# Gates spread by TensorE, 15 zero products, single-pace VectorE steps and redrawn orders in a gated cross-attention and FFN kernel

**Profiler page.** The page is one execution under the profiler, slowest core; times in us unless marked ns, Lnnn a source line. Parts: engine busy times, 40 slices in busy tenths (PEclk is TensorE's granted clock), DMA queues, the critical chain, the costliest instruction groups (busy, mean ns, idle before and its releaser), DMA issues.

```text
span 128.4 us, 2510 instructions
## 1 busy us (share of the span) xinstructions
PE 120.5 (94%) x846; PEld 103.4 (81%) x846; DVE 92.7 (72%) x209; ACT 90.6 (71%) x142; POOL 86.9 (68%) x68
## 2 busy tenths in 40 slices
PE   6969999999998999999999999999997999999970
PEld 4748879989987998988999798999895984446850
DVE  2174899998999966993999954682864947777650
ACT  3199998999399999419799782597935839765000
POOL 3259642899579999999993999996599508800000
PEclk9999999999999999999999999999999999999999
DMA  3996299979991999267400330073000000000055
GB/s 77 378 307 176 80 397 302 163 114 158 354 358 63 176 169 147 54 205 256 162 5 0 65 121 0 5 224 105 0 0 5 3 0 0 0 0 0 0 165 167
DMA packets 33924, 15.93 MB, mean 124 GB/s; under 512 B 25716, under 2 KB 32632, under 8 KB 33912
## 3 DMA queue, kind: packets, MB, share of 16 engines
q1 hardware_dynamic: 33912, 15.77, 46.2%
HBM read 14.72 MB, written 1.05 MB: 123 GB/s over the span
## 4 chain that ended last, share of the span: by engine, by line
PE 66%; DVE 19%; ACT 9%; issue 3%; DVEq 0%; ACTq 0%
PE pv L755 16%; PE pv L759 8%; PE ring L724 7%; PE scores L779 7%; PE ring L795 5%; PE scores L737 5%; PE scores L741 5%; PE scores L742 5%; PE pv L801 4%; DVE sp L617 3%; DVE pT_lo L599 3%; DVE cr L607 3%; DVE wg L645 2%; ACT bias L506 2%; DVE cTl_a L599 2%
## 5 line engine op out<-in xcount | busy, mean ns | idle before, releaser
L599 DVE TENSOR_TENSOR pT_lo<-ring,pT_hi 128x512 fp32r<-128x512 f32 (+1 forms) x32 | 18.2, 582 | 8.2 <-ACT pT_hi L480 8.2
L480 ACT ACTIVATE pT_hi<-ring 128x512 fp32r<-128x512 f32 (+1 forms) x32 | 15.5, 507 | 11.4 <-PE ring L724 7.8
L422 POOL TENSOR_TENSOR chl_a<-cn,chl_a 128x1024 fp32r<-128x1024 f32 x8 | 19.2, 2399 | 6.4 <-ACT chl_a L495 6.4
L755 PE MATMUL pv<-chl_a,pT_hi 128*128 128x256 f32 x128 | 18.5, 287 | 0.6 <-DVE xs L640 0.6
L617 DVE CUSTOM_DVE_ANT_0 sp<-scores,bias 128x1024 f32<-128x1024 f32 (+1 forms) x16 | 15.7, 983 | 2.9 <-PE scores L742 1.8
L755 PEld LDWEIGHTS pv<-chl_a,pT_hi 128*128 128x128 f32 x128 | 16.4, 189 | 1.1 <-DVE xs L640 0.8
L422 POOL TENSOR_TENSOR chl_b<-cn,chl_b 128x1024 fp32r<-128x1024 f32 (+1 forms) x8 | 13.1, 1637 | 5.2 <-ACT chl_b L495 4.8
L724 PE MATMUL ring<-ident,sp 128*128 128x128 f32 (+1 forms) x104 | 15.7, 273 | 0.8 <-DVE pT_lo L599 0.8
L515 ACT ACTIVATE sp<-sp,nb,sc 128x1601 f32<-128x1601 f32 x8 | 13.8, 1725 | 1.6 <-DVE nb L624 1.6
L436 POOL TENSOR_TENSOR ws<-ws,wg 128x1024 f32<-128x1024 f32 x6 | 14.3, 2386 | 0.6 <-DVE wg L645 0.6
L437 POOL TENSOR_TENSOR wq<-ws,wg 128x1024 bf16<-128x1024 f32 x6 | 14.3, 2386 | 0.5
(11 more groups left out here) (78 smaller groups left out, 277.7 us busy)
## 6 DMA issues: line engine op xcount, KB each, us to landing
cn<-in_ctx_dram SPq DMA_DIRECT2D x12, 512.0 KB, 5.3
cb<-in_ctx_dram SPq DMA_DIRECT2D x16, 192.0 KB, 4.2
ws<-in_L_ffn_w_gating_dram SPq DMA_DIRECT2D x4, 512.0 KB, 5.4
ws<-in_L_ffn_w_linear_dram SPq DMA_DIRECT2D x2, 512.0 KB, 3.8
out_dram<-xs SPq DMA_DIRECT2D x8, 128.0 KB, 1.8
mrow<-in_mask_BxS_bk_dram SPq DMA_DIRECT2D x4, 200.1 KB, 5.8
xs<-in_x_dram SPq DMA_DIRECT2D x1, 512.0 KB, 6.3
cn<-in_ctx_dram SPq DMA_DIRECT2D x4, 65.0 KB
```

The costliest lines, as they stand in the source:

```text
L422: nc.gpsimd.tensor_tensor(chl(b, g)[0:parts, :, D:2 * D], cn[0:parts, t0:t1, :], chl(b, g)[0:parts, :, 0:D].bitcast(f32), ALU.subtract).th ...
L480: nc.scalar.activation(dst, bank_view(f, size), ACT.Copy, scale=-FOLD if f[0] == "X" else 1.0).then_inc(hi_ready, 1)
L599: nc.vector.tensor_tensor(dst, bank_view(f, size), hi.bitcast(f32), ALU.subtract).then_inc(freed, 1)
L755: nc.tensor.matmul(pv[:, 0:D], pT_hi[0:parts, t, :], ctx[0:parts, t - t0, D * part:D * (part + 1)], start=(t == 0 and part == 0), stop=False)
```

**Timings so far.**

| | before |
|---|---|
| time, median of 3 runs | 129.25 us (128.34 to 129.93) |
| profiled execution, time | 130.21 us |
| profiled execution, span | 128.4 us |
| TensorE busy | 120.5 us (94%) |
| VectorE busy | 92.7 us (72%) |
| ScalarE busy | 90.6 us (71%) |
| GpSimd busy | 86.9 us (68%) |
| DMA, mean over the span | 124 GB/s |

**Reference program.**

```python
def reference(x, ctx_2048, mask_BxS2_bk0, g_xattn, g_ffn, L0_ffn_w_gating, L0_ffn_w_linear):
    # x (4, 256, 256), ctx (4, 1601, 256), w_gating (2, 256, 1024), w_linear (1024, 256)
    x = x + tanh(g_xattn[0]) * xattn(layernorm(x), ctx_2048, mask_BxS2_bk0)
    x = x + tanh(g_ffn[0]) * ffn(layernorm(x), L0_ffn_w_gating, L0_ffn_w_linear)
    return x

def xattn(h, memory, mask):              # float32
    scores = einsum('bsd,bmd->bsm', h, memory) / sqrt(256)
    scores = where(mask[:, None, :], scores, -1e30)
    out = einsum('bsm,bmd->bsd', softmax(scores), memory)
    return where(any(mask, axis=-1)[:, None, None], out, 0)

def ffn(h, w_gating, w_linear):          # operands in float8 e4m3, results in bfloat16
    gate = gelu(h @ w_gating[0])
    return (gate * (h @ w_gating[1])) @ w_linear
```

**Modification.** The two gates are loaded as one row of two numbers by ScalarE's queue at its start, where the sync queue broadcast each to 128 partitions later on; a TensorE product with a column of ones spreads them, and ScalarE takes the tanh from PSUM. TensorE makes 15 zero products where it made 22. Two operations of VectorE take another form: the addition of epsilon becomes a tensor-tensor operation, and the maximum of the weight grid one with a scalar and two tensors. The row bound becomes a step of its own (P). The weighted sum of a tile takes its groups in any order. All six lists of steps are new.

```diff
-    WARM = 22
+    WARM = 15
...
     SP_ORDER = steps("""
-        x0 c0:0 x1 c0:2 c0:3 c0:1 m0 m1 x2 c1:0 g x3 c1:2 c1:1 w0 c1:3 b2 w1 c2:0 m3 c2:1 w2 m2 b3 c2:3 w3 c2:2
-        c3:1 w4 c3:3 c3:0 w5 c3:2 o3 o1 o2 o4 o5 o0 o6 o7""")
+        c0:1 x0 c0:2 c0:3 c0:0 x1 m0 x2 c1:1 x3 c1:3 c1:0 c1:2 m1 w0 b2 c2:0 w1 m3 w2 c2:1 m2 c2:3 b3 c2:2
+        w3 c3:0 c3:3 c3:1 c3:2 w4 w5 o0 o2 o3 o4 o1 o5 o6 o7""")
...
     PE_ORDER = steps("""
-        X0 C0:1 C0:0 C0:4 C0:6 C0:5 S0:0 X1 C0:3 C0:2 S0:3 S0:2 S0:1 C1:1 C1:0 X2 S1:0 S1:1 S1:3 T0:1 T0:0 C1:3
...
+        C0:2 C0:3 X0 C0:4 C0:5 C0:6 S0:1 C0:0 C0:1 X1 S0:2 S0:0 C1:3 S0:3 C1:2 X2 S1:1 S1:0 C1:1 C1:0 S1:2
...
-        H11 H12 H13 H14 H15 Y0 Y1 Y2 Y3 Y4 Y5 Y6 Y7""")
+        H4 H5 N3 H6 H7 H8 H9 H10 H11 Y0 H12 H13 H14 H15 Y1 Y2 Y3 Y4 Y5 Y6 Y7""")
...
+    def weighing(j):
+        return [s[2] for s in PE_ORDER if s[0] == "V" and s[1] == j]
...
-            def load_gates():
-                for i, g in enumerate((g_xattn, g_ffn)):
-                    sp_eng.dma_start(graw[:, i:i + 1], g.rearrange("(a b) -> a b", a=1).broadcast_to([P, 1])).then_inc(g_in, 16)
...
-                actor.wait_ge(g_in, 32)
-                nc.scalar.activation(tg[:], graw[:], ACT.Tanh).then_inc(tg_ready, 1)
+                actor.wait_ge(g_spread, 1)
+                nc.scalar.activation(tg[:], pv[:, 0:2], ACT.Tanh).then_inc(tg_ready, 1)
...
+            for i, g in enumerate((g_xattn, g_ffn)):
+                actor.dma_start(graw[:, i:i + 1], g.rearrange("(a b) -> a b", a=1)).then_inc(g_in, 16)
...
-                nc.vector.tensor_scalar(eps_[:, tiles[0]:tiles[-1] + 1], mv_[:, tiles[0]:tiles[-1] + 1, 1], EPS, None,
-                                        ALU.add).then_inc(var, 1)
+                nc.vector.tensor_tensor(eps_[:, tiles[0]:tiles[-1] + 1], mv_[:, tiles[0]:tiles[-1] + 1, 1],
+                                        eps[:, 0:len(tiles)], ALU.add).then_inc(var, 1)
...
+            def row_bound(j):
+                dve.wait_ge(sc_ready, pool_f[("F", xpart(j))])
+                dve.wait_ge(masked, masked_by(j))
+                nc.vector.tensor_scalar(nb[:, j:j + 1], mx[:, j, 0:1], mx[:, j, 1:2], nsc[:, j:j + 1],
+                                        ALU.max, ALU.mult).then_inc(nb_ready, 1)
...
-                nc.vector.tensor_scalar(wg[:, :], wg[:, :], GRID_MIN * 2.0 ** 20, None, ALU.max).then_inc(wg_ready, 1)
+                nc.vector.scalar_tensor_tensor(out=wg[:, :], in0=wg[:, :], scalar=GRID_MIN * 2.0 ** 20, in1=wg[:, :],
+                                               op0=ALU.max, op1=ALU.max).then_inc(wg_ready, 1)
...
             def weigh(j, g):
                 b = j // QT
-                if g == 0 and j >= 1:
-                    pe.wait_ge(pv_used, dve_a[("A", j - 1)])
+                first, last_g = weighing(j)[0], weighing(j)[-1]
+                if g == first:
+                    if j == 0:
+                        pe.wait_ge(tg_ready, 1)
+                    else:
+                        pe.wait_ge(pv_used, dve_a[("A", j - 1)])
...
             for _ in range(WARM):
                 nc.tensor.matmul(pv[:, 0:BANK // 2], warm[:, 0:P], warm[:, :], start=True, stop=True)
+            pe.wait_ge(ones_ready, 1)
+            pe.wait_ge(g_in, 32)
+            nc.tensor.matmul(pv[:, 0:2], ones[:, :], graw[:, :], start=True, stop=True).then_inc(g_spread, 1)
```

More of the change, by code:

```diff
@@ L76, in gated_cross_attention_ffn @@
     SP_ORDER = steps("""
-        x0 c0:0 x1 c0:2 c0:3 c0:1 m0 m1 x2 c1:0 g x3 c1:2 c1:1 w0 c1:3 b2 w1 c2:0 m3 c2:1 w2 m2 b3 c2:3 w3 c2:2
-        c3:1 w4 c3:3 c3:0 w5 c3:2 o3 o1 o2 o4 o5 o0 o6 o7""")
+        c0:1 x0 c0:2 c0:3 c0:0 x1 m0 x2 c1:1 x3 c1:3 c1:0 c1:2 m1 w0 b2 c2:0 w1 m3 w2 c2:1 m2 c2:3 b3 c2:2
+        w3 c3:0 c3:3 c3:1 c3:2 w4 w5 o0 o2 o3 o4 o1 o5 o6 o7""")
     ACT_ORDER = steps("""
-        K0 X0 R0:0 C0:1 C0:0 K1 R0:2 C0:6 C0:4 C0:5 R0:1 X1 C0:3 C0:2 B0 K2 R0:3 C1:1 X2 C1:0 E0 R1:1 T0:1 T0:0
@@ L81, in gated_cross_attention_ffn @@
[L81 to L85, removed]
-    DVE_ORDER = steps("""
[L87 to L92, removed]
+        R0:1 K0 C0:2 C0:3 X0 R0:3 R0:2 C0:4 C0:5 C0:6 R0:0 C0:0 K1 C0:1 X1 B0 K2 C1:3 R1:1 X2 C1:2 E0 C1:1 J
@@ new lines, in gated_cross_attention_ffn @@
+        C1:0 T0:0 T0:3 K3 R1:0 C1:6 C1:5 W0 T0:2 T0:1 C1:4 E1 B1 T1:2 T1:3 D2:1 T1:1 K4 T1:0 W1 R1:3 E2 X3
+        D2:2 T2:1 D2:0 R2:0 T2:0 R2:1 B2 R1:2 C2:6 T2:2 T2:3 E3 L1 X4 L0 T3:3 T3:0 D3:1 T3:1 T3:2 R2:3 E4
+        D3:0 R2:2 T4:2 W2 T4:0 T4:3 D3:2 B3 R3:1 C3:6 T4:1 N0 R3:0 E5 T5:0 W3 T5:3 T5:2 L2 T5:1 L3 E6 N1
+        R3:2 T6:3 T6:2 W4 R3:3 E7 T6:1 T6:0 H0 T7:2 T7:3 T7:1 T7:0 L4 H1 W5 L5 L6 H2 N2 H3 L7 H4 H5 N3 H6 H7
+        H8 H9 H10 H11 H12 H13 H14 H15""")
+    DVE_ORDER = steps("""
+        G0 C0:2 C0:3 X0 C0:4 C0:5 G1 C0:6 C0:0 C0:1 X1 G2 M0:0 C1:3 M0:1 P0 X2 C1:2 G3 C1:1 C1:0 T0:0 T0:3
+        M1:0 M1:1 C1:6 P1 C1:5 W0 T0:2 T0:1 G4 C1:4 O0 A0 D2:1 T1:3 T1:2 U0 M2:0 M2:1 P2 T1:1 D2:0 D2:2 M3:1
+        T1:0 X3 O1 O2 A1 T2:0 M3:0 T2:1 W1 U1 T2:3 C2:6 P3 T2:2 M4:0 X4 A2 M4:1 T3:3 D3:1 T3:0 P4 D3:0 T3:2
+        M5:0 T3:1 D3:2 O3 T4:2 T4:0 M5:1 T4:3 A3 W2 U2 P5 M6:0 C3:6 U3 M6:1 P6 O4 T4:1 T5:0 W3 A4 T5:3 O5
+        T5:1 U4 T5:2 M7:0 M7:1 P7 T6:2 T6:3 W4 A5 T6:1 U5 T6:0 T7:2 O6 A6 T7:3 O7 T7:1 U6 T7:0 H0 H1 W5 A7
+        U7 H2 H3 H4 H5 H6 H7 H8 H9 H10 H11 H12 H13 Y0 H14 Y1 H15 Y2 Y3 Y4 Y5 Y6 Y7""")
@@ L93, in gated_cross_attention_ffn @@
     POOL_ORDER = steps("""
-        F0 Z0:0 Z0:2 Z0:1 Z0:3 F1 Z1:1 Z1:0 F2 F3 I0 D2:0 I1 D2:2 D2:1 Q0 Z2:1 Z1:3 Z1:2 I2 D3:0 Z2:0 D3:1 Q1 Q2
-        Z2:3 Z2:2 D3:2 Q3 F4 I3 Z3:1 Q4 Z3:0 Z3:3 Z3:2 Q5 I4 Q6 Q7 I5""")
+        Z0:1 Z0:2 Z0:3 F0 Z0:0 F1 Z1:1 Z1:0 F2 I0 D2:1 Z1:3 F4 Q0 D2:2 F3 D2:0 Z2:0 Z1:2 Q1 Z2:1 I1 D3:1
+        Z2:3 D3:0 Z2:2 D3:2 I2 Q2 Z3:0 Q3 I3 Q4 Z3:2 Z3:3 Z3:1 Q5 I4 Q6 Q7 I5""")
     PE_ORDER = steps("""
-        X0 C0:1 C0:0 C0:4 C0:6 C0:5 S0:0 X1 C0:3 C0:2 S0:3 S0:2 S0:1 C1:1 C1:0 X2 S1:0 S1:1 S1:3 T0:1 T0:0 C1:3
@@ L98, in gated_cross_attention_ffn @@
[L98 to L102, removed]
@@ L103, in gated_cross_attention_ffn @@
-        H11 H12 H13 H14 H15 Y0 Y1 Y2 Y3 Y4 Y5 Y6 Y7""")
+        C0:2 C0:3 X0 C0:4 C0:5 C0:6 S0:1 C0:0 C0:1 X1 S0:2 S0:0 C1:3 S0:3 C1:2 X2 S1:1 S1:0 C1:1 C1:0 S1:2
+        T0:0 S1:3 T0:3 C1:5 V0:0 C1:6 T0:2 S2:0 V0:3 T0:1 C1:4 S2:1 V0:2 V0:1 T1:2 S2:3 T1:3 T1:1 S2:2 V1:2
+        X3 T1:0 V1:3 S3:0 S3:2 S3:3 V1:1 T2:1 V1:0 T2:0 T2:2 S3:1 V2:0 V2:1 T2:3 C2:6 S4:1 S4:0 V2:3 S4:3 X4
+        S4:2 T3:3 T3:1 V2:2 S5:0 T3:0 S5:1 T3:2 V3:3 V3:0 S5:2 V3:2 T4:0 T4:2 T4:3 S5:3 V3:1 S6:0 S6:1 N0
+        T4:1 C3:6 V4:2 S6:2 S6:3 V4:0 T5:0 V4:3 S7:0 V4:1 T5:3 T5:2 T5:1 S7:1 S7:3 S7:2 N1 V5:2 T6:3 V5:3
@@ L105, in counted @@
+        T6:2 T6:1 V5:1 V5:0 T6:0 H0 V6:3 V6:2 V6:0 T7:2 V6:1 T7:3 T7:1 T7:0 H1 V7:2 V7:1 V7:3 V7:0 N2 H2 H3
+        H4 H5 N3 H6 H7 H8 H9 H10 H11 Y0 H12 H13 H14 H15 Y1 Y2 Y3 Y4 Y5 Y6 Y7""")
     def counted(order, letters):
@@ L115, in gated_cross_attention_ffn @@
     dve_m, dve_o, dve_a, dve_u = (counted(DVE_ORDER, c) for c in "MOAU")
-    dve_nb = {s: n + 1 for n, s in enumerate(s for s in DVE_ORDER if s[0] == "M" and s[2] == 1)}
+    dve_p = counted(DVE_ORDER, "P")
     dve_w, dve_h, dve_y = (counted(DVE_ORDER, c) for c in "WHY")
@@ L181, in gated_cross_attention_ffn @@
         neg = sb("neg", [P, 1], f32)
-        graw = sb("graw", [P, 2], f32)
+        eps = sb("eps", [P, QT], f32)
+        graw = sb("graw", [1, 2], f32)
+        ones = sb("ones", [1, P], f32)
         tg = sb("tg", [P, 2], f32)
@@ L219, in gated_cross_attention_ffn @@
         dve_link = sem("dve_link")
+        ones_ready = sem("ones_ready")
+        g_spread = sem("g_spread")
         tg_ready = sem("tg_ready")
@@ L387, in _ @@
                     load_w(s[1])
-                elif s[0] == "g":
-                    load_gates()
                 elif s[0] == "o":
@@ L513, in exp @@
                 actor.wait_ge(sc_ready, pool_f[("F", xpart(j))])
-                actor.wait_ge(nb_ready, dve_nb[("M", j, 1)])
+                actor.wait_ge(nb_ready, dve_p[("P", j)])
                 nc.scalar.activation(sp[:, j % 2, 0:K], sp[:, j % 2, 0:K], ACT.Exp, bias=nb[:, j:j + 1],
@@ L638, in add_attention @@
                 dve.wait_ge(fo_ready, dve_o[("O", j)])
-                dve.wait_ge(weighed, pe_weigh[("V", j, NG - 1)])
+                dve.wait_ge(weighed, pe_weigh[("V", j, weighing(j)[-1])])
                 nc.vector.scalar_tensor_tensor(out=xs[:, j, :], in0=pv[:, 0:D], scalar=fo[:, j:j + 1],
@@ L657, in _ @@
             nc.vector.memset(warm[:], 0.0).then_inc(warm_ready, 1)
+            link(nc.vector.memset(eps[:], EPS))
             nc.vector.memset(cn[64:96, NF, :], 0.0).then_inc(pad_zero, 1)
             nc.vector.memset(neg[:], -NEG).then_inc(neg_ready, 1)
+            nc.vector.memset(ones[:], 1.0).then_inc(ones_ready, 1)
             for s in DVE_ORDER:
@@ L669, in _ @@
                     mask_max(s[1], s[2])
+                elif s[0] == "P":
+                    row_bound(s[1])
```

(4 more changed lines are left out.)

**Predicted.** The prediction took TensorE to bound the kernel where most of the change acts. From 129.25 us it took 1.2 (start), 0.4 (orders) and 0.3 (VectorE), giving 127.35, said as 127.3 us, within 125.0 to 129.8.

**After the run.** New time over old: 1.0273, so slower.

The change makes the kernel slower: 133.06 us (median of 4 runs, 132.26 to 133.39) where the kernel before takes 129.59 us beside it; the ratio is 1.0273, with a 95% interval of 1.0182 to 1.0363. That it is slower is clear of the noise; whether by more than 2% is not.

What follows compares the result with a forecast made beforehand.

Steps and rivals of the forecast that it cites:

- at single pace I estimate about 1.2 us for the wide one and 0.2 us for the narrow one, so VectorE gets back about 2 us: VectorE, 20 to 40 us: the 2.05 us maximum and 1.51 us addition shorten at single pace, giving back about 2 us.
- TensorE has no idle time between 20 and 40 us, so what VectorE gains there counts at most 0.3 us.: 20 to 40 us: TensorE is busy 20.00 of 20.00 us, so VectorE's regained time counts at most 0.3 us.
- The gain is at the start: Kernel start: 15 zero products instead of 22 end about 1.5 us earlier, freeing the first real product; counted 1.2 us.
- The slow pace may last into real work.: TensorE's start: with fewer zero products, their half pace (221 ns each) may continue into real products; no separate size.
- Orders, 0.4 us: 40 to 100 us: free group order and redrawn orders may close some of TensorE's 1.5 us idle; counted 0.4 us.
- The strongest way to slower: Low clock through the first 6 us of real products plus TensorE gaps from new orders: 3 us, 132.3 us; slower 0.10.

**Why the prediction was wrong.**

The prediction was 127.3 us, within 125.0 to 129.8; the time is 133.06 us.

**Main cause.** The new forms of the two VectorE operations make VectorE late, and the delay reaches TensorE. The addition of epsilon on one column now waits for GpSimd's running subtraction, where it had not waited before; the maximum of the weight grid meets the same wait in either form and then works some 0.53 us longer each time. With both put back, and all else of the change kept, the kernel takes 125.99 us where it took 133.06 us; with both put into the kernel before, and nothing else but the column of epsilons that the addition reads, it takes 134.25 us, 5.6 us more than the 128.64 us beside it. Put alone into the kernel of 125.99 us, the new addition costs 4.0 us and the new maximum 2.3 us.

**The step that failed: "at single pace I estimate about 1.2 us for the wide one and 0.2 us for the narrow one, so VectorE gets back about 2 us".** I took the long cases of before, an addition of epsilon on two columns (1.51 us) and a maximum of the weight grid (2.05 us), as waits that the new forms would end, and gave the new forms their bare work. With the new forms as the only change these same two steps took 1.50 and 2.59 us: no wait ended. The bare work I had right: the shortest are 1.21 us (wide) and 0.16 us (narrow). But the wide one had needed only 0.68 us in its old form, so each of the six lost some 0.53 us, which the sum left out. In both forms it ended a fixed time after the GpSimd operation that it met: 0.55 us in the old one, 1.08 us in the new.

The narrow addition lost more. What I left out is that the new form has a second tensor input in SBUF: ten of the 13 work on a single column, and in the old form these took 0.15 us even while GpSimd subtracted (from 7.80 us, beside a subtraction from 7.79 us that took 2.36 us); in the new form the same step took 2.34 us and ended with the subtraction. In the kernel after six of these ten were held until GpSimd's operation ended, for 0.24 to 2.27 us; with the old forms and the same orders all ten took 0.15 us. The additions on two columns took as long in either form (1.18 and 1.06 us, 1.09 and 1.07 us). So the change ended no wait and brought it to one-column additions that had been free of it. All 19 operations together take 23.8 us in the kernel after where they took 10.4 us before; 4.0 us of the difference stay with the old forms, mostly because under the new orders the old maximum waits longer for GpSimd (10.5 us for six, 7.0 us before).

It is not the operation as such. VectorE's other tensor-tensor subtractions, with one input in PSUM and one in SBUF, keep their time in the kernel after through all of GpSimd's work:

```profile
L602 DVE TENSOR_TENSOR pT_lo<-ring,pT_hi x32: 243/680/693, 22.8 to 106.1; 128x512 fp32r<-128x512 f32 x24, 65x128 fp32r<-65x128 f32 x8
```

The longest of 32 took 693 ns (the columns are the least, the median and the most in ns), while GpSimd was busy 69% of the span.

The Trainium skill, "SBUF — State Buffer", section "Who interferes with whom", states this rule: a VectorE instruction with two SBUF inputs contends with a GpSimd instruction that reads SBUF, as one in a two-port mode does, while one with at most one SBUF input outside those modes does not. The traces agree, with 2.34 us against 0.15 us for the one-column addition and 693 ns at most for the subtraction from PSUM. By that rule both new forms, with two SBUF inputs, contend with GpSimd's subtractions, so neither could end a wait.

**TensorE has no idle time between 20 and 40 us, so what VectorE gains there counts at most 0.3 us.** That bounds a gain and says nothing on a loss: in the kernel after one addition held for 2.27 us made the row maximum behind it late, and TensorE, which needed the bank that the maximum frees, stood idle for 2.03 us. Soon after this gap its granted clock was 0.50 from 41 to 44 us, the 1.2 GHz level, and its 288-column products followed each other every 0.24 us, where in the kernel with the two old forms, at a granted clock of 1.00 (2.4 GHz), it was 0.13 us. This seems to cost some tenths where it happens: with the maximum alone put back, the three of ten executions with a mean clock of 0.985 to 0.987 took 130.57 to 130.74 us, the other seven 129.26 to 130.28 us. It is not needed for the loss: the four timed executions of the kernel after had mean granted clocks of 0.987, 0.987, 0.999 and 1.000, and took 133.39, 133.00, 132.26 and 133.12 us.

**"The gain is at the start", 1.2 us, was wrong as a gain in time.** With 15 zero products in place of 22 as the only change, the kernel before took 128.95 us beside 128.76 us, a ratio of 1.0016 (0.9974 to 1.0059). Its first scores did start 1.59 us earlier in the profile, so the zero products do hold the first real product back, but the median did not fall. Where those microseconds go is open, and the two profiles cannot tell: the one with 15 is of an execution of 128.03 us, among the shortest of its ten, the one of before of 130.21 us, above the medians of its kernel.

**The slow pace may last into real work.** This happened: behind the 15 zero products the first eight transposes of the context took 1.90 us in the kernel after and 1.06 us in the same kernel with the two old forms. In three of the five profiles with 15 it was 1.7 us or more, in two 1.1 us or less. It is not needed for the loss, which came with 22 zero products too; what it costs by itself no run separates. The pace of a zero product, 221 ns, was said to be half that of a later product, eight of which take 1.18 us; that makes 148 ns each, so by these figures it is two thirds.

**Orders, 0.4 us, were sized too small.** All the rest of the change, without the two new forms, makes the kernel faster by 2.3% (ratio 0.9767, 0.9706 to 0.9827), some 2.7 us by the medians, 125.99 and 128.64 us, where my terms for the start and the orders together were 1.6 us. With 22 zero products it still takes 126.18 us beside 128.76 us, so most of it comes from the new lists of steps, the row bound as a step of its own, the free group order or the new load of the gates. These were not tried one by one. Between 40 and 100 us TensorE idles 0.30 us in this kernel's profile, against 1.37 us before (the prediction said 1.5 us).

**The strongest way to slower** was named with 132.3 us, near the time that came, but for another reason: a low clock at the start and gaps of the new orders. With the two old forms the new orders left TensorE no idle time between 20 and 80 us, and the long gap was gone; that the number came near was luck.

**What to carry to other kernels.**

Before a VectorE operation is rewritten to escape a wait for GpSimd, count its tensor inputs in SBUF: here a second one made a one-column addition take up to 2.34 us where it had taken 0.15 us, and everything behind it in VectorE's order waited with it. Check on one long case that the rewrite ends the wait, and charge the rewrite for its longer work: the wide maximum waited as long as before and worked 1.21 us instead of 0.68 us. Such a wait shows as a long duration, not as idle time, so compare the least and the most of one line, and lay the ends of the long ones beside GpSimd's timeline. When a change has several parts, time each alone before adding them up: here a gain of 2.3% was hidden under a loss of about 5% (133.06 against 125.99 us).

**What the runs showed of the hardware that I had not expected.**

- A VectorE instruction with two SBUF tensor inputs, of one element per partition, is held until GpSimd's running subtraction ends: 2.34 us beside 2.35 us.
- The same addition with one tensor input takes 0.15 us beside that subtraction when it has one column, but was held for 1.51 us with two columns (before) and for 1.09 and 1.07 us (the kernel after with the two old forms).
- The maximum on 1024 columns met the same wait in either form: it ended 0.54 to 0.56 us after the GpSimd operation that held it with one tensor input, and 1.07 to 1.09 us after with two, as its unheld work was 0.68 and 1.21 us.
- It goes both ways. In the kernel after, GpSimd's power on two columns, 0.70 us in the kernel before, took 1.69 us when it started at 27.53 us, in the middle of VectorE's wide maximum of 1.80 us from 26.85 us.
- With 15 zero products in place of 22 the first scores started 1.59 us earlier in the profile, and the time did not move (ratio 1.0016, 0.9974 to 1.0059).
